# Three groups of routing moved from GpSimd to VectorE, one block less before the last experts, and half of the last stage's X matmuls turned into a VectorE addition

**Trace summary.** How to read it: one execution, slowest core, us unless ns; L and a number is a source line. 1 busy time by engine, 2 the same in 40 slices (tenths; PEclk the granted TensorE clock), 3 DMA queues, 4 the chain that set the end, 5 groups by cost and what they waited for, 6 DMA issues and landing times. The chain is left out here.

```text
span 4177.9 us, 77148 instructions
## 1 busy us (share of the span) xinstructions
PE 3262.2 (78%) x23624; PEld 1971.2 (47%) x23624; DVE 3183.3 (76%) x12412; ACT 2340.8 (56%) x4408; POOL 1688.6 (40%) x1692
## 2 busy tenths in 40 slices
PE   4777776999899969999979996886777777676168
PEld 1222222444477744444456664554555555554056
DVE  6999996666588865556578875886999999997055
ACT  5999995333366634444446654664666666665020
POOL 5777773000100012222244444223246666666650
PEclk9999998999899989999999998998555555655575
DMA  2000004100000000000000000000001100000037
GB/s 71 5 5 5 5 5 174 70 1 1 7 9 8 9 25 1 1 1 1 1 17 15 15 13 4 2 2 11 12 27 46 39 18 6 5 4 2 9 95 203
DMA packets 112625, 98.97 MB, mean 24 GB/s; under 512 B 65004, under 2 KB 95928, under 8 KB 109277
## 3 DMA queue, kind: packets, MB, share of 16 engines
q1 hardware_dynamic: 88670, 78.97, 6.7%
q0 software_dynamic: 14336, 10.87, 0.8%
q10 hardware_dynamic: 9216, 4.20, 0.4%
HBM read 55.57 MB, written 57.97 MB: 27 GB/s over the span
## 5 line engine op out<-in xcount | busy, mean ns | idle before, releaser
L393 PE MATMUL PS<-IDENT,a_T 128*77 128x128 f32 (+1 forms) x3584 | 618.0, 311 | 149.1 <-ACT a_Pr L528 115.4
L1012 ACT ACTIVATE l_H<-l_H 128x2048 f32<-128x2048 f32 (+2 forms) x256 | 597.9, 2719 | 2.8 <-POOL l_H L1064 2.7
L393 PEld LDWEIGHTS PS<-IDENT,a_T 128*77 128x77 f32 (+1 forms) x3584 | 480.4, 170 | 249.1 <-issue 91.7
L1064 POOL TENSOR_TENSOR l_H<-l_feat,l_text 128x4096 f32<-128x4096 f32 x64 | 450.6, 7041 | 131.0 <-PE PS L968 130.3
L968 PE MATMUL PS<-l_H,l_wide 128*32 128x512 f32 (+1 forms) x2560 | 331.9, 594 | 165.4 <-ACT l_H L1012 165.3
L1086 DVE TENSOR_TENSOR l_H<-PS,l_text 128x2048 f32<-128x2048 f32 (+1 forms) x192 | 411.6, 2146 | 2.1 <-ACT l_text L1039 2.1
L530 ACT ACTIVATE a_Pr<-PS 77x512 f32<-77x512 f32 (+1 forms) x640 | 375.3, 587 | 53.9 <-PE PS L393 53.7
L408 PE MATMUL PS<-a_Pr,a_vaug 77*32 77x128 f32 (+1 forms) x7168 | 307.2, 317 | 7.6 <-issue 3.1
L2099 POOL DMA_INDIRECT expert_rows<-e3r_row,e3r_rows_at x256 | 254.3, 993 | 86.6 <-issue 73.5
L616 POOL TENSOR_TENSOR a_T<-a_mx,a_T 128x616 f32<-128x616 f32 x128 | 155.7, 1217 | 313.9 <-DVE a_mx L682 313.8
L338 PE MATMUL PS<-a_kblk,a_qT 32*128 32x308 f32 (+1 forms) x2048 | 238.6, 540 | 23.9 <-ACT a_kblk L542 6.6
(11 more groups left out here) (302 smaller groups left out, 8307.1 us busy)
## 6 DMA issues: line engine op xcount, KB each, us to landing
expert_shares<-e_zero SPq DMA_DIRECT2D x16, 1024.0 KB, 22.6
e3c_four<-expert_shares SPq DMA_DIRECT2D x64, 256.0 KB, 3.3
e_w<-in_L_ffn_w SPq DMA_DIRECT2D x14, 512.0 KB
e3x_xin<-expert_rows SPq DMA_DIRECT2D x32, 200.0 KB
expert_rows<-e_zero SPq DMA_DIRECT2D x6, 1024.0 KB, 8.7
a_cT<-in_ctxT SPq DMA_DIRECT2D x128, 38.5 KB, 1.8
X<-in_x SPq DMA_DIRECT2D x8, 512.0 KB, 7.2
expert_rows<-e3r_row,e3r_rows_at POOLq DMA_INDIRECT x256
```

Source lines behind the costliest of these rows:

```text
L393: last = pe.transpose(PS[0:keys, 4 + g % 2, j * S:(j + 1) * S], T[:, u, c:c + keys], m.IDENT[:, :])
L1012: act.activation(cells, cells, ACT.Tanh).then_inc(q[f"tanh{part}"], 1)
L1064: pool.tensor_tensor(H[:, a, lo * S:hi * S].rearrange("p (t f) -> p t f", f=S), bcast(feat[:, a, :], 1, hi - lo), bcast(text[:, a, lo:hi], ...
```

**Starting point.**

- median of three timed runs: 4141.17 us
- profiled execution, whole: 4179.66 us
- its span: 4177.9 us
- TensorE, VectorE, ScalarE, GpSimd busy: 78%, 76%, 56%, 40% of the span
- routing after the last attention step, up to the entry to the experts: about 3851 to 3956 us
- experts: 3959 to 4081 us
- last stage: 4081 to 4178 us

**Reference program.**

```python
x = x + _L3_xattn_ref(_layernorm(x), ctx_1024, ctx_1024, ...)
x = x + _L3_ffn_ref(_layernorm(x), L3_ffn_router_w, L3_ffn_w1, L3_ffn_w2)

# _L3_ffn_ref, for each token
probs_all = softmax(x @ router_w)              # 64 experts
top_p, top_i = top_k(probs_all, 4)             # each token picks 4
# each expert takes its tokens in order; its buffer has CAP = 128 places
pos = (number of earlier tokens that picked the same expert)
buf[expert, pos] = x[token]                    # beyond 128: not written
g = silu(buf @ w1[:, :64]) * (buf @ w1[:, 64:])
y = g @ w2
perm_y = y[expert_id, pos]   # a pos beyond the buffer reads its last place
out[token] = sum over its 4 experts of prob * perm_y
```

**Modification.** Three parts that are independent of each other:

1. `probabilities` of group 15, `chosen` of groups 14 and 15, and `place` and `fill_rows` of groups 13, 14 and 15 are issued by VectorE instead of GpSimd, in the same steps. `deviations`, `pads`, probabilities(13) and (14), chosen(13) and every `scatter` stay on GpSimd.
2. `own`, `rank` and `hid` are allocated for the whole layer. Their two loads and the clearing of `hid` move to the block ahead of the layer's attention, and the small block between routing and experts goes.
3. In the last stage the matmul with the identity is left out for odd batches. VectorE adds X to the first half of `two` for them, waits for that addition, and goes on as before.

```diff
+    late_weighed, late_chosen, late_placed = NG - 1, NG - 2, NG - 3
@@ load
-                 (slot0[:, :], t["c_slot0"]), (code[:, :], t["c_token"])]
+                 (slot0[:, :], t["c_slot0"]), (code[:, :], t["c_token"]), (own[:, :], t["c_own"]),
+                 (rank[:, :], t["c_rank"])]
@@ prepare
+        dve.memset(hid[:, :, :], 0.0)
@@ pool_first, pool_end
-        if v == 0 and have(c - 3):
+        if v == 0 and have(c - 3) and c - 3 < late_weighed:
             probabilities(pool, c - 3)
-        if v == 2 and have(c - 3):
+        if v == 2 and have(c - 3) and c - 3 < late_placed:
             place(pool, c - 3)
-        if v == 0 and have(c - 3):
+        if v == 0 and have(c - 3) and c - 3 < late_chosen:
             chosen(pool, c - 3)
-        if v == 2 and have(c - 3):
+        if v == 2 and have(c - 3) and c - 3 < late_placed:
             fill_rows(pool, c - 3)
@@ vector_first
+        if v == 0 and have(c - 3) and c - 3 >= late_weighed:
+            probabilities(dve, c - 3)
+        if v == 2 and have(c - 3) and c - 3 >= late_placed:
+            place(dve, c - 3)
@@ vector_last
+        if v == 0 and have(c - 3) and c - 3 >= late_chosen:
+            chosen(dve, c - 3)
+        if v == 2 and have(c - 3) and c - 3 >= late_placed:
+            fill_rows(dve, c - 3)
@@ layer3, ahead of the experts
-            with nc.Block() as block:
-                @block.sync
-                def _(sp):
-                    sp.dma_start(own[:, :], t["c_own"]).then_inc(q["consts"], 16)
-                    sp.dma_start(rank[:, :], t["c_rank"]).then_inc(q["consts"], 16)
-
-                @block.vector
-                def _(dve):
-                    dve.memset(hid[:, :, :], 0.0)
-                    dve.wait_ge(q["consts"], 32)
@@ last stage, tensor
-                    pe.matmul(PS[:, s % 4, 0:D], wfT[half, s // 2 * S:(s // 2 + 1) * S], lastT[half, :],
-                              start=True, stop=False)
-                    pe.matmul(PS[:, s % 4, 0:D], m.IDENT[:, :], m.X[:, s, :], start=False, stop=True) \
-                        .then_inc(q["far"], 1)
+                    last = pe.matmul(PS[:, s % 4, 0:D], wfT[half, s // 2 * S:(s // 2 + 1) * S], lastT[half, :],
+                                     start=True, stop=s % 2 == 1)
+                    if s % 2 == 0:
+                        last = pe.matmul(PS[:, s % 4, 0:D], m.IDENT[:, :], m.X[:, s, :], start=False, stop=True)
+                    last.then_inc(q["far"], 1)
@@ last stage, vector
+                        if w % 2:
+                            dve.tensor_tensor(two[:, w, 0:D], two[:, w, 0:D], m.X[:, s - 1, :], ALU.add) \
+                                .then_inc(withx, 1)
+                            dve.wait_ge(withx, (s - 1) // 2 + 1)
```

More of the change, by code:

```diff
@@ L1821, in clear_rows, with make_router @@
     sp.wait_ge(m.s_cleared, n)
-def make_router(nc, m, t, ctx, wfT, row):
+def make_router(nc, m, t, ctx, wfT, row, own, rank, hid):
     n = "L3_ffn_"
@@ L2043, in pads, with probabilities, chosen @@
         pool.memset(rows_of(i)[:, :, D + E:ROW], -1.0).then_inc(q["padded"], 1)
-    def probabilities(pool, i):
+    def probabilities(eng, i):
         prob = rows_of(i)[:, :, D:D + E]
-        pool.wait_ge(q["rec"], i + 1)
-        pool.tensor_tensor(prob, prob, bcast(rec[:, :], 2, E), ALU.mult).then_inc(q["prob"], 1)
-    def chosen(pool, i):
+        eng.wait_ge(q["rec"], i + 1)
+        eng.tensor_tensor(prob, prob, bcast(rec[:, :], 2, E), ALU.mult).then_inc(q["prob"], 1)
+    def chosen(eng, i):
@@ L2058, in chosen @@
         for g in range(G):
             if g or i:
-                pool.wait_ge(q["ahead"], G * i + g)
+                eng.wait_ge(q["ahead"], G * i + g)
             out = ahead[:, u, g + 1, :] if g < G - 1 else ahead[:, (u + 1) % 2, 0, :]
-            pool.tensor_tensor(out, ahead[:, u, g, :], mask[:, u, g * E:(g + 1) * E], ALU.add).then_inc(q["ahead"], 1)
-    def place(pool, i):
+            eng.tensor_tensor(out, ahead[:, u, g, :], mask[:, u, g * E:(g + 1) * E], ALU.add).then_inc(q["ahead"], 1)
@@ L2065, in place @@
+    def place(eng, i):
         u = i % 2
[L2066 to L2070, removed]
+        eng.wait_ge(q["posc"], i + 1)
+        eng.tensor_scalar(near[:, :], posc[:, :], CAP - 1.0, None, ALU.min).then_inc(q["near"], 1)
+        eng.tensor_scalar(over[:, :], posc[:, :], float(CAP), float(SLOTS), ALU.is_ge, ALU.mult).then_inc(q["over"], 1)
+        eng.wait_ge(q["near"], i + 1)
+        eng.tensor_tensor(by_expert(key[:, :]), by_expert(near[:, :]), bcast(slot0[:, :], 1, G), ALU.add) \
@@ L2071, in place @@
             .then_inc(q["key"], 1)
[L2072 to L2075, removed]
+        eng.wait_ge(q["over"], i + 1)
+        eng.tensor_tensor(far[:, :], over[:, :], mask[:, u, :], ALU.mult).then_inc(q["far"], 1)
+        eng.wait_ge(q["key"], i + 1)
+        eng.tensor_tensor(near[:, :], key[:, :], mask[:, u, :], ALU.mult).then_inc(q["kept"], 1)
@@ L2076, in place @@
         if i >= 1:
[L2077 to L2080, removed]
+            eng.wait_ge(q["skeytop"], i)
+        eng.wait_ge(q["far"], i + 1)
+        eng.wait_ge(q["kept"], i + 1)
+        eng.tensor_tensor(skey[:, :], near[:, :], far[:, :], ALU.add).then_inc(q["skey"], 1)
         if i >= 1:
-            pool.wait_ge(q["wfTps"], i)
@@ L2230, in layer3 @@
         lastT = sb("last", [2 * E, D])
+        own, rank = sb("own", [CAP, E]), sb("rank", [CAP, K])
+        hid = sb("hid", [CAP, 2, 4 * I])
         q = Signals(ctx, nc, "e3", [
-            "consts", "coded", "meta", "in0", "in1", "in2", "in3", "xT", "xTs",
+            "coded", "meta", "in0", "in1", "in2", "in3", "xT", "xTs",
             "up", "gate", "hid", "hidT", "hidTs", "down", "rank", "ress", "held", "sent0", "sent1", "sent2", "sent3",
@@ L2239, in layer3 @@
             row = inner.enter_context(nc.sbuf_tensor("e3r_row", [S, 3, G * ROW], F32))
-            router = make_router(nc, m, t, inner, wfT, row)
+            router = make_router(nc, m, t, inner, wfT, row, own, rank, hid)
             def weights(sp, i):
@@ L2256, in sc @@
                 return inner.enter_context(nc.sbuf_tensor(f"e3x_{name}", shape, dt))
-            own, rank = sc("own", [CAP, E]), sc("rank", [CAP, K])
             xin = sc("xin", [CAP, 4, 2 * ROW])
@@ L2261, in layer3 @@
             gated = sc("gated", [CAP, 2, 2 * I])
-            hid = sc("hid", [CAP, 2, 4 * I])
             hidT = sc("hidT", [2 * I, 2, 2 * CAP])
@@ L2445, in layer3 @@
             done = inner.enter_context(nc.sbuf_tensor("e3c_done", [S, 4, D], F32))
+            withx = Signals(inner, nc, "e3c", ["withx"])["withx"]
             block = inner.enter_context(nc.Block())
```

21 lines of the change are left out of this document (11 added, 10 removed).

**Effect.** Run time went down by 1.1%.

| | before | after |
|---|---|---|
| median of four timed runs (lowest to highest), us | 4141.25 (4141.11 to 4141.62) | 4097.62 (4096.81 to 4098.31) |
| profiled execution, us | 4179.66 | 4097.73 |

The ratio is 0.9894, with a 95% interval of 0.9877 to 0.9912: 43.6 us less, where 46.7 were forecast. The time lies within the range, 3.1 us over the predicted 4094.5.

A forecast was written before the change was run, and what follows sets the result against it. No single engine bounds the kernel: VectorE in the attention, GpSimd's queue in the routing's tail, TensorE in the last stage. 23.8 + 2.5 - 0.95 + 21.4 = 46.7 us off 4141.17 gives 4094.5; range 4088 to 4106.

The forecast's parts named there:

- The tail: End of the routing, group 12's last scatter to group 15's: GpSimd's queue sets it; 23.8 us less.
- P: Start of GpSimd's probabilities(14) in the routing's tail, forecast at 3870.1; later steps there are counted from it.
- The ports: Routing tail: VectorE and GpSimd meet at memory; taken as no cost, rival loses 3 to 5 us, chance 0.12.
- the row that I read as VectorE giving way and GpSimd never: A small VectorE operation takes 168 ns, once 392, while GpSimd's indirect DMA stays at 970 to 976 in all 64.
- The entry: Last scatter to the experts' loads: 2.5 us less; two loads ahead of the attention cost 0.95; net 1.55 less.
- The last stage: Final stage: 32 batches lose 0.72 us each, 23.1, less 1.4 and 0.3: 21.4 us less.
- That gives back 1.4 us: Last stage's start: TensorE runs four batches ahead in 4.3 us, not 5.8, then waits for the first `done`.
- TensorE wants 1.085 a batch: Last stage: TensorE's own need per batch in us with the odd batches' identity matmul gone, from 1.447 before.
- the rival's transfers: Last stage: transfers pace it at 1.2 us a batch, giving 15.5 less instead of 21.4: 4100.4; chance 0.18.
- My signs: Included, for the last stage, TensorE at 2.17 us for two batches without waits for `done`, DMA share over 0.95.
- The clock's case: Last stage: TensorE's clock rises, transfers' 1.0 us a batch decides, 27.2 us less: 4088.7; chance 0.07.
- Not slower: Rival: VectorE's X-addition wait bounds the last stage; whole kernel slower only from 2.1 us for addition and wait; chance 0.02.

The follow-up runs named there:

- second profile of before: The kernel before, unedited, profiled again: execution 4143.83 us; timed 4144.51 against 4143.26, ratio 1.0003.
- the first profile: The original profiled execution of the unedited kernel before: 4179.66 us, 38.5 above its own timed median.
- experiment 7: The kernel after without X in the last stage, neither identity matmul nor addition, so the residual is missing from the output: 4098.14 us, ratio 0.9893.
- 12: The kernel after with probabilities(14), pads(15), eight small operations of deviations(15) on VectorE, eight share buffers, 1760 unused bytes ahead of them: 4094.52 us, ratio 0.9883.
- experiment 4: The kernel before with only the last stage's part of the change: 4122.82 us against 4143.26, ratio 0.9951.
- the two profiles of after: The kernel after, profiled at its first measurement (timed 4097.62 us) and once more unedited (timed 4099.7, ratio 0.9893).
- experiment 6: The kernel after with X added by VectorE in every batch and no identity matmul left: 4100.92 us, ratio 0.9897.

**Why the prediction was right, and where it was not.**

- **The tail: 23.8 forecast, 24.06 between the profiles, 23.7 timed alone.** It was right step by step. The addresses of group 13 let GpSimd start 0.77 behind them; the first eight scatters took 11.52; from P = 3856.47 the next scatter came at P + 4.20 (forecast 4.1), group 14's addresses were ready at P + 11.6 (11.9), needed at P + 14.8 (14.4), group 15's ready at P + 21.5 (23). Only the absolute times moved: the addresses of 13 were there 3.4 us behind group 12's last scatter, not 6.9, and the second profile of before has that stretch 2.6 shorter too. It was a hold-up of the first profile, and since it stood on both sides of the difference it did no harm.
- **The ports.** The prediction took nothing and kept up to 5 us. Two scatters took 1.25 and 1.20 instead of 0.97: 0.51 us. In the other direction one VectorE operation of 0.29 took 0.57, ending about with the scatter beside it. So the row that I read as VectorE giving way and GpSimd never was half of the truth. The Trainium skill's rule (SBUF — State Buffer, Who interferes with whom), by which a DMA issued from GpSimd waits, had the direction that I denied. But it was not the copies and one-input operations that did it here: two-input operations ran beside both long scatters, and the one-input one was itself held up. The price of 5 us, reckoned as if each of 12 operations held up a scatter, was ten times too high. It hangs on the moment at which they meet: in experiments 7 and 12 no scatter is stretched like this, and the 40 take 50.91 and 50.84 instead of 51.40.
- **The entry: 2.5 forecast, 2.53 measured; the two loads 0.95 forecast, 0.56 to 0.66 measured.** The issues cost 0.47 each, as reckoned. But the profile's wait runs to the last load's landing, and that came 1.71 behind the issue (2890.46 to 2892.17), where `code` needed 2.07. The memset of `hid`, 0.48 long at 2892.50, was hidden.
- **The last stage: 21.4 forecast, 19.77 between the profiles, 20.4 timed alone.** The mis-sized term is the start, "That gives back 1.4 us". The first nine batches come no sooner than before: their last `done` is 12.9 us behind the first load (4031.72 - 4018.84), and was 13.2 (4058.67 - 4045.47); with no X at all (experiment 7) it is 13.3. Only the other 55 gain, 55 x (1.447 - 1.087) = 19.8. So the start gives back 9 x 0.36 = 3.2 of the 23.1, the transfers having set its pace already. Beside it one step had the right number for a false reason: "TensorE wants 1.085 a batch". It wants 0.73 where it may run ahead and 0.93 in mid-stage (1.86 for two), as neighbouring 64-row passes run together. In experiment 4 the whole stage ran at 1.032, below the 1.085. What paces the stage is the rival's transfers, at 1.087 and 1.088 a batch in the two profiles of after, inside the bounds that I had for them (1.0 and 1.23) and not at the rival's 1.2. The sum had put 1.09 in for them, so it did not suffer; that this value was so near is luck in part, since the same code ran at 1.018 to 1.111. Experiment 7 shows it best: with X nowhere, and both engines busy at most 7.6 of 10, the pace is 1.070. My signs were right in the 2.17 us for two batches and the DMA share over 0.95, and wrong in that there would be no waits for `done`: TensorE's weight loads have 28. The prices for slower transfers (13.5 at 1.23 a batch, 15.5 at 1.2) also left out the 1.4 of the start, with which they are 12.5 and 14.4; nothing came to hang on them.
- **The clock.** 0.50, the 1.2 GHz level, in every stretch of the last stage in every kernel, also with TensorE busy 6.9 of 10. The clock's case did not come, and it could have brought little, since TensorE was not what was late.
- **The sum.** Against the second profile of before the forecast of 46.7 stands against 46.4, and hides misses that cancel: 1.6 too much for the last stage, 0.3 too little for the tail, 0.4 too much cost for the loads, and two stretches not forecast, the experts' stage (0.7 longer) and the one ahead of the tail (1.3 shorter, the loads left out). The timed 43.6 is smaller because that profile of before lay 2.6 above the 4141.25 of the runs beside after. Taking the gain over unscaled from an execution 38.5 us too long was right: 35.8 of it lay in stretches that the change does not touch or that cancel.
- **Not slower.** VectorE's wait for the X addition cost nothing that a row shows. Even one in every batch (experiment 6) left the time where it was.

**What to carry to other kernels.**

When work is taken off the engine that bounds a stage, look at how its remaining instructions run beside one another, and read the room that the next resource has from a short run at its full pace (1.0 us a batch at the start of this stage, where 1.087 came of it) rather than from its share: 0.85 at 231 GB/s became 0.97 at 293, 1.27 times the rate for 1.14 times the share. Work on the last groups of a pipeline belongs on the engine that has run dry there, as long as the timeline shows its results some us ahead of the queue that needs them. A profile that stands above its own timed median should be taken again before its stages are read.

**What the runs showed of the hardware.**

- **Matmuls on different halves of the rows run side by side.** Weights of 64x128 on rows 0 to 63 and on 64 to 127, one behind the other: four instructions (two batches) in 0.80 us, where two alone take 0.76 to 0.79. With no X in the stage (experiment 7) the first four batches go through in 1.22 us, at the granted clock of 0.50 of that stretch:

```profile
4018.27 1.22 PE L2466 MATMUL PS<-e_last,e_wfT 64*128 64x128 f32 x8 [13.05 <-PEq L2270]
```

  In before every such pass stood behind a 128-row one, and took its 0.72 alone. The Trainium skill says as much (TensorEngine Tiling (Array Packing), Key Properties): different tiles load weights and multiply in parallel. The trace agrees, and no tile mode was asked for by the program beyond operands on those rows. No run has two 64-row passes on the same half next to each other, so that it takes different halves is not shown by a contrast of its own.
- **A pass of another row form costs more than the pass.** Four 128-row passes in a row (L298 above, 2892.17) take 2.08 us at a granted clock of 0.50, so (2.08 - 0.79) / 3 = 0.43 for each further one. In the last stage of before, at the same clock, where 64-row and 128-row passes alternate, each takes 0.72. A change of the PSUM tile is not the reason: the passes of experiment 7 change it every time, and the second two of its first four batches cost 1.22 - 0.79 = 0.43 together. That the 0.29 between come from the alternation fits all these rows, and no run isolates it. So a matmul pass that is taken out from between two others can save more than its own time.
- **Loads and stores together run near 300 GB/s** in this stage: 290 to 306 in the full stretches of 10 us in after, 245 to 333 in all kernels with four buffers and this change, up to 357 with eight. With eight buffers the waits move from loads to stores.
- **The pace of the same transfers differs by a tenth** between executions and placements, 1.018 to 1.111 us a batch with four buffers, and the cause is open.
- **The experts' stage took 99.2 to 99.6 us** in all six profiles of kernels whose code up to there is that of after, and 98.3 to 98.7 in all others but the first profile of before. It repeats, and the traces show where it arises: from SyncE's first load of the stage to VectorE's first operation on it (`e3x_which`) pass 3.48 to 3.86 us in these six, and 2.39 to 2.64 in all others. Why that first load lands later stays open.
